# Graph attention on 8 cores: more kept rows, branches and weights on POOL, and the statistics of chunks 1 and 2 turned round

## The diff under test

Four things are changed together. In chunk 0, 44 kept tiles instead of 38 go to POOL, and in chunk 1, 38 instead of 32. POOL makes eight of chunk 0's weights instead of four, and the branch tiles of 8 tiles of chunk 1 and 4 of chunk 2; these used to be ACT's. The branch tile is now 1 or 0 by a strict comparison, and the parts that multiply it are D and minus E, not multiples of both. In chunks 1 and 2 the statistics are no longer 128-column loads of the mask and of the branch tile with 7 columns moving (6 instructions of 7 or 6 columns for a tile of 384 rows, 4 for one of 256). Now the seven parts are loaded, and the whole tile of 384 or 256 columns moves, once for the mask and once for the branch, into one of four 32-row groups of the bank by turns. The bank is cleared first, and at the end ACT copies it, PE turns it with three (or two) small matmuls, and DVE reads the row sums from there. The spreading of chunk 1's tau is moved from tile 60 to tile 62, and all of `scale_h` runs ahead of chunk 0's products.

```diff
-    KEPT_TURNS = ("DPPDP", "DP", 8 * "DPDPD" + 24 * "D")
+    KEPT_TURNS = ("DPPDPPDPPP", "DPPDP", 8 * "DPDPD" + 24 * "D")
+    BRANCH_TURNS = ("A", "AAAPAAAA", "AAAAAAAPAAAAAAAA")
-    TAU_AT = (60, 58)
+    ROWS_COPY_AT = (57, 53)
+    ROWS_TURN_AT = (58, 54)
+    TAU_AT = (62, 58)
-    POOLED = (20, 31, 42, 52)
+    POOLED = (15, 21, 27, 33, 39, 45, 51, 57)
-    SCALED_FIRST = 12
+    SCALED_FIRST = 16
+    CLEAR_AT = 54
...
-            nc.gpsimd.tensor_scalar(minus_D[:, :], D_col, -1.0, None, ALU.mult).then_inc(D_split, 1)
-            three_parts(nc.gpsimd, pool, minus_D[:, :], 1, D_split)
-            nc.gpsimd.tensor_scalar(twice_E[:, :], E_col[:, :], 2.0, None, ALU.mult).then_inc(E_split, 1)
-            three_parts(nc.gpsimd, pool, twice_E[:, :], 4, E_split)
+            three_parts(nc.gpsimd, pool, E_col[:, :], mask_parts, 4, 2, E_split)
+            three_parts(nc.gpsimd, pool, D_col, branch_parts, 0, 0, D_split)
...
+            def branches(c, j):
+                wait_weights(pool, c, j)
+                wait_branch_free(pool, c, j)
+                nc.gpsimd.tensor_scalar(branch_of(c, j), weights_of(c, j)[0], b_col[:, j:j + 1], None,
+                                        ALU.is_gt).then_inc(branch_pool, 1)
+            made = NT
             for c in range(NC):
                 for j in range(NT):
+                    for g in range(made, weights_until(c, j - 1)):
+                        if branch_maker(g // NT, g % NT) == "P":
+                            branches(g // NT, g % NT)
+                    made = weights_until(c, j - 1)
...
-                    if c == 0 and j % 4 == 0 and SCALED_FIRST + j // 4 < NH:
-                        scale_h(SCALED_FIRST + j // 4)
...
+                    if c + 1 < NC and j == ROWS_COPY_AT[c]:
+                        act.wait_ge(stat_done, (c + 2) * NT)
+                        nc.scalar.copy(totals_sb[0:TOTALS, 0:WIDTHS[c + 1]],
+                                       stat_ps[(c + 1) % 2][0:TOTALS, 0:WIDTHS[c + 1]])\
+                          .then_inc(totals_copied, 1)
-                    if c + 1 < NC and j == TAU_AT[c] + 2:
+                    if c + 1 < NC and j == TAU_AT[c] + 1:
                         tau_copy(c + 1)
...
+            def clear(c):
+                if c == 2:
+                    dve.wait_ge(sums_ready, 3)
+                nc.vector.memset(stat_ps[c % 2][:, :], 0.0).then_inc(bank_cleared, 1)
+
+            def turned_sums(c):
+                dve.wait_ge(totals_turned, c)
+                turned = o_ps[:, 0:3 * NRC[c]].rearrange("p (r k) -> p r k", k=3)
+                nc.vector.tensor_copy(rows(sums, c)[:, :, 0], turned[:, :, 0]).then_inc(sums_ready, 1)
+                nc.vector.tensor_copy(rows(sums, c)[:, :, 1], turned[:, :, 1]).then_inc(sums_ready, 1)
+                nc.vector.tensor_copy(rows(count, c), turned[:, :, 2]).then_inc(sums_ready, 1)
...
-                    if c + 1 < NC and j == sums_at[c]:
-                        row_sums(c + 1)
+                    if c + 1 < NC and j == ROWS_TURN_AT[c] + 1:
+                        turned_sums(c + 1)
                         threshold(c + 1)
...
+            def tiled_stats(c, j):
+                if j == 0:
+                    pe.wait_ge(bank_cleared, c)
+                at, w = 64 * (j % 2), WIDTHS[c]
+                stat = stat_ps[c % 2]
+                nc.tensor.matmul(stat[at:at + 7, 0:w], mask_parts[:, j, :], mask_of(c, j),
+                                 start=(j < 2), stop=(j >= NT - 2))
+                nc.tensor.matmul(stat[at + 32:at + 39, 0:w], branch_parts[:, j, :], branch_of(c, j),
+                                 start=(j < 2), stop=(j >= NT - 2)).then_inc(stat_done, 1)
+
+            def turn_totals(c):
+                pe.wait_ge(totals_copied, c)
...
+                for i in range(NRC[c]):
+                    last = nc.tensor.matmul(o_ps[:, 3 * i:3 * i + 3], totals_sb[0:TOTALS, i * P:(i + 1) * P],
+                                            pick[0:TOTALS, :], start=True, stop=True)
+                last.then_inc(totals_turned, 1)
...
+                if c:
+                    tiled_stats(c, j)
+                    return
...
+                    if c + 1 < NC and j == ROWS_TURN_AT[c]:
+                        turn_totals(c + 1)
```

More of the change, by code:

```diff
@@ L88, in factored_attention @@
     STEEPER = float(2 ** 126)
+    JUST_ABOVE = 1 + 2.0 ** -23
     TINY = 1e-30
@@ L124, in factored_attention @@
         mask_parts = sb("mask_parts", [P, NT, 7], bf16)
-        branch_parts = sb("branch_parts", [P, NT, 6], bf16)
-        minus_D = sb("minus_D", [P, NT])
-        twice_E = sb("twice_E", [P, NT])
+        branch_parts = sb("branch_parts", [P, NT, 7], bf16)
+        fold = sb("fold", [P, 32])
+        pick = sb("pick", [P, 3])
+        totals_sb = sb("totals_sb", [P, max(WIDTHS[1:])])
         x_col = sb("x_col", [P, 2, NR])
@@ L170, in factored_attention @@
         SK = 8
+        TOTALS = 32 * 3 + 7
         banks_zeroed = sem("banks_zeroed")
@@ L221, in factored_attention @@
         branch_done = sem("branch_done")
+        branch_pool = sem("branch_pool")
         stat_done = sem("stat_done")
+        pick_ready = sem("pick_ready")
+        bank_cleared = sem("bank_cleared")
+        totals_copied = sem("totals_copied")
+        totals_turned = sem("totals_turned")
         direct_done = sem("direct_done")
@@ L378, in factored_attention, with branch_maker, wait_branch, wait_branch_free @@
         BRANCHED = [g for g in range(NC * NT) if not is_direct(g // NT, g % NT)]
+        def branch_maker(c, j):
+            return BRANCH_TURNS[c][j % len(BRANCH_TURNS[c])]
+        def wait_branch(eng, c, j):
+            same = sum(branch_maker(g // NT, g % NT) == branch_maker(c, j)
+                       for g in BRANCHED if g < c * NT + j)
+            eng.wait_ge(branch_pool if branch_maker(c, j) == "P" else branch_done, same + 1)
+        def wait_branch_free(eng, c, j):
+            n = branches_before(c, j)
+            if n >= NV:
+                eng.wait_ge(stat_done, BRANCHED[n - NV] + 1)
+        def branch_of(c, j):
+            return branch[:, branches_before(c, j) % NV, 0:WIDTHS[c]]
         def wait_weights(eng, c, j):
@@ L391, in weights_until @@
             return min(NC * NT, (c + 1) * NT + j + 1 + LEAD + gain)
-        sums_at = [min(j for j in range(NT) if weights_until(c, j) >= (c + 2) * NT) + SUMS_AFTER
-                   for c in range(NC - 1)]
+        for c in range(NC - 1):
+            assert weights_until(c, ROWS_COPY_AT[c] - 2) >= (c + 2) * NT
         def weights_of(c, j):
@@ L411, in column, with three_parts @@
             return tensor[:, :, i:i + 1].rearrange("p t a -> p (t a)")
-        def three_parts(engine, eng, values, first, done):
+        def three_parts(engine, eng, values, parts, first, spare, done):
             for i in range(3):
-                eng.wait_ge(done, 2 * i + 1)
-                engine.tensor_copy(column(mask_parts, first + i), values).then_inc(done, 1)
+                if i:
+                    eng.wait_ge(done, 2 * i)
+                engine.tensor_copy(column(parts, first + i), values).then_inc(done, 1)
                 if i < 2:
-                    eng.wait_ge(done, 2 * i + 2)
-                    left = rest[:, (first // 3) * 2 + i, :]
-                    engine.tensor_tensor(left, values, column(mask_parts, first + i), ALU.subtract)\
+                    eng.wait_ge(done, 2 * i + 1)
+                    left = rest[:, spare + i, :]
+                    engine.tensor_tensor(left, values, column(parts, first + i), ALU.subtract)\
                           .then_inc(done, 1)
@@ L471, in _ @@
             nc.gpsimd.memset(a3[:, 2:3], 1.0).then_inc(consts_ready, 1)
+            nc.gpsimd.memset(column(branch_parts, 3), 0.0).then_inc(parts_ready, 1)
+            nc.gpsimd.memset(mask_parts[:, :, 0:3], 0.0).then_inc(parts_ready, 1)
             nc.gpsimd.memset(eps_col[:, :], EPS).then_inc(consts_ready, 1)
@@ L484, in _ @@
             pool.wait_ge(b_ready, 1)
-            nc.gpsimd.tensor_scalar(b_steep[:, :], b_col[:, :], -STEEP, None, ALU.mult)\
+            nc.gpsimd.tensor_scalar(b_steep[:, :], b_col[:, :], JUST_ABOVE, -STEEP, ALU.mult, ALU.mult)\
               .then_inc(steep_ready, 1)
+            pool.wait_ge(E_ready, 1)
+            three_parts(nc.gpsimd, pool, E_col[:, :], mask_parts, 4, 2, E_split)
+            nc.gpsimd.tensor_copy(column(mask_parts, 3), valid[:, :]).then_inc(valid_copied, 1)
             pool.wait_ge(D_valid, 1)
-            nc.gpsimd.tensor_scalar(minus_D[:, :], D_col, -1.0, None, ALU.mult).then_inc(D_split, 1)
-            three_parts(nc.gpsimd, pool, minus_D[:, :], 1, D_split)
-            pool.wait_ge(E_ready, 1)
-            nc.gpsimd.tensor_scalar(twice_E[:, :], E_col[:, :], 2.0, None, ALU.mult).then_inc(E_split, 1)
-            three_parts(nc.gpsimd, pool, twice_E[:, :], 4, E_split)
-            nc.gpsimd.tensor_copy(column(mask_parts, 0), valid[:, :]).then_inc(valid_copied, 1)
```

(66 more changed lines are left out.)

## What the kernel has to compute

```python
h = input @ W
e = leaky_relu((h @ a_src)[:, None] + (h @ a_dst)[None, :], negative_slope=0.2)
valid = (adj > 0) & (h.sum(axis=1) != 0)[None, :]
att = softmax(where(valid, e, NEG), axis=1)
att = where(valid, att, 0.0)
L = valid.sum(axis=1)
attention = where(att >= 1e-4, att, 0.0) * L[:, None]
attention = where((att.max(axis=1) > 1e-4)[:, None], attention, 0.0)
x = layernorm(x + elu(h + attention @ h))
```

## Where the time went without the edit

| what | before |
|---|---|
| median time of 3 runs | 236.2 us (234.62 to 236.29) |
| the profiled execution's own time | 235.68 us |
| its span on the slowest core | 233.9 us |
| PE matmul busy | 197.9 us (85%) |
| DVE busy | 195.4 us (84%) |
| ACT busy | 153.8 us (66%) |
| POOL busy | 127.1 us (54%) |
| chain that ended last: PE `products` | 34% of the span |
| chain that ended last: DVE `weights` (L800) | 18% of the span |
| DVE waiting for the last statistics (L818), 2 times | 1.8 us |
| ACT waiting for the spread tau (L612), once | 6.3 us |
| DVE waiting for the copied tau (L811), once | 1.3 us |

### Its profile

The page is one execution under the profiler, slowest core; times in us unless marked ns, Lnnn a source line. Parts: engine busy times, 40 slices in busy tenths (PEclk is TensorE's granted clock), DMA queues, the critical chain, the costliest instruction groups (busy, mean ns, idle before and its releaser), DMA issues.

```text
span 233.9 us, 4608 instructions; the slowest of 8 cores (230.2 to 233.9 us)
## 1 busy us (share of the span) xinstructions
PE 197.9 (85%) x1623; PEld 129.6 (55%) x1623; DVE 195.4 (84%) x463; ACT 153.8 (66%) x314; POOL 127.1 (54%) x166
## 2 busy tenths in 40 slices
PE   8698539899986299899999979999999699999900
PEld 7013439766435256566655646665656358888800
DVE  2003799999999999999999899999999776999560
ACT  2012889875777599799999689898999227800020
POOL 1015856997232089878778556676675636900000
PEclk9999967999996569999999999999999979999975
DMA  3998999999399927736754533843400002000100
GB/s 65 288 345 135 151 157 170 166 138 157 57 177 142 170 43 136 137 50 104 128 95 79 91 50 58 137 71 55 88 0 1 0 3 90 1 0 5 65 7 28
DMA packets 6798, 22.46 MB, mean 96 GB/s; under 512 B 1008, under 2 KB 1520, under 8 KB 6768
## 3 DMA queue, kind: packets, MB, share of 16 engines
q0 software_dynamic: 4608, 16.78, 44.4%
q1 hardware_dynamic: 2160, 5.31, 7.2%
HBM read 38.34 MB, written 0.52 MB: 166 GB/s over the span
## 4 chain that ended last, share of the span: by engine, by line
PE 38%; DVE 33%; DMA 9%; issue 7%; POOL 4%; ACT 3%; SPq 2%; DVEq 0%; ACTq 0%
PE acc_ps L1239 34%; DVE q_sb L800 18%; DVE mask L700 7%; DMA q_sb<-in_xT 5%; DMA mask<-in_adjT 5%; POOL q_sb L514 3%; DVE q_sb L811 2%; PE stat_ps L1192 2%; PE stat_ps L1184 2%; ACT branch L604 1%; POOL mask L467 1%; SPq L431 1%; ACT above L643 1%; DVE tau_sb L836 1%; DVE tau_sb L839 1%
## 5 line engine op out<-in xcount | busy, mean ns | idle before, releaser
L1239 PE MATMUL acc_ps<-q_sb,hD 128*128 128x384 f32 (+1 forms) x384 | 123.6, 469 | 3.5 <-DVE q_sb L811 2.0
L604 ACT ACTIVATE branch<-q_sb,b_steep 128x384 bf16<-128x384 f32 (+1 forms) x178 | 95.3, 568 | 22.5 <-DVE q_sb L800 22.1
L514 POOL TENSOR_TENSOR q_sb<-q_sb,above 128x384 f32<-128x384 f32 (+1 forms) x86 | 77.0, 909 | 39.2 <-ACT above L643 38.1
L800 DVE SCALAR_TENSOR_TENSOR q_sb<-rho_ps,b_col,mask 128x384 f32<-128x384 f32 (+1 forms) x188 | 97.0, 558 | 0.2
L1239 PEld LDWEIGHTS acc_ps<-q_sb,hD 128*128 128x128 f32 x384 | 70.3, 193 | 37.8 <-POOL q_sb L514 10.2
L643 ACT ACTIVATE above<-tau_row,E_steep 128x384 bf16<-128x384 f32 (+1 forms) x86 | 49.0, 582 | 1.0 <-POOL q_sb L514 0.2
L1184 PEld LDWEIGHTS stat_ps<-mask_parts,mask 128*128 128x128 bf16 x512 | 29.0, 98 | 35.8 <-ACT branch L604 21.9
L1184 PE MATMUL stat_ps<-mask_parts,mask 128*128 128x7 bf16 (+1 forms) x512 | 31.9, 168 | 16.2 <-ACT branch L604 15.8
L467 POOL DMA_DIRECT2D mask<-in_adjT x32 | 21.2, 672 | 31.0 <-DMA q_sb<-in_xT 15.1
L811 DVE SCALAR_TENSOR_TENSOR q_sb<-tau_ps,E_even,q_sb 128x256 f32<-128x256 f32 (+1 forms) x74 | 35.3, 517 | 1.3 <-ACT tau_row L612 1.3
L700 DVE TENSOR_SCALAR mask<-mask 128x1536 bf16<-128x1536 bf16 (+2 forms) x32 | 29.1, 908 | 1.5 <-DMA mask<-in_adjT 1.5
(11 more groups left out here) (125 smaller groups left out, 111.2 us busy)
## 6 DMA issues: line engine op xcount, KB each, us to landing
mask<-in_adjT POOLq DMA_DIRECT2D x16, 384.0 KB, 8.5
mask<-in_adjT POOLq DMA_DIRECT2D x8, 768.0 KB, 8.1
q_sb<-in_xT SPq DMA_DIRECT2D x8, 512.0 KB, 10.4
mask<-in_adjT POOLq DMA_DIRECT2D x8, 512.0 KB, 5.3
q_sb<-in_x_own SPq DMA_DIRECT2D x1, 512.0 KB, 3.2
out_dram<-q_sb SPq DMA_DIRECT2D x2, 192.0 KB, 2.4
out_dram<-q_sb SPq DMA_DIRECT2D x1, 128.0 KB, 2.5
W_sb<-in_W SPq DMA_DIRECT2D x1, 64.0 KB, 1.9
```

Source lines behind the costliest of these rows:

```text
L514: nc.gpsimd.tensor_tensor(place, place, above[:, m % NB, 0:WIDTHS[c]], ALU.mult)\
L604: nc.scalar.activation(branch[:, n % NV, 0:WIDTHS[c]], weights_of(c, j)[0], ACT.Sigmoid, bias=b_steep[:, j:j + 1], scale=STEEP).then_inc(b ...
L800: nc.vector.scalar_tensor_tensor(out=place, in0=rho_ps[c % 2][:, 0:WIDTHS[c]], scalar=b_col[:, j:j + 1], in1=mask_of(c, j), op0=ALU.max, o ...
L1239: nc.tensor.matmul(acc_ps[c % 2][:, 0:WIDTHS[c]], hD[:, j, :], weights_of(c, j)[0], start=(j == 0), stop=(j == NT - 1)).then_inc(mm_done, 1)
```

## Measured

Slower: a run takes 4.3% more time than it did.

The changed kernel takes 246.1 us (median of four, 245.25 to 247.17) against 235.6 us before on the same chip: a ratio of 1.043, 95% interval 1.039 to 1.047. It is slower by 4.3%, where 232 us were forecast. A few executions of any kernel run some per cent longer with one die at a lower clock (one of seven of the kernel before took 248.5 us), and the ratios here are of the others.

A forecast was written before the change was run, and what follows sets the result against it. The prediction took DVE and PE together to bound the kernel while chunks 0 and 1 are multiplied. From 236.2 us it took 2 (chunk 0's stage), 3 (chunk 1's), 1 (first stage), added 1.7 (hand-over): about 232 us, range 227 to 238.

The forecast's parts named there:

- POOL's load in chunk 0's stage: POOL, chunk 0's stage: 38 us busy of 47, plus six kept tiles and eight branches, less four scalings: 44.7 us.
- nearly full: POOL in chunk 0's stage, at 44.7 us of work, taken to limit that stage's gain to 2 us at most.
- The hand-over: Row sums pass over ACT and PE before DVE, and PE meets chunk 2's tau later: costs 1 to 2 us.
- The first stage: The stage up to the first tau: forecast to gain about 1 us.
- PE's statistics: PE, four tiles: 24 short instructions of 0.6 us become eight of 384 columns, overlapping, about 0.6 us or less.
- The strongest way to a slower kernel: Long statistics matmuls don't run side by side on PE: some 250 us; chance of any slower kernel 0.16.
- DVE's relief: DVE loses kept tiles and weights, gains small work: 7 to 8 us off, 3.6 in each of chunks 0 and 1.

## Looking back

### Why the prediction was wrong

The main cause of the slower kernel is that POOL was given more than chunk 0's stage holds. That stage went from 57.6 to 67.4 us with POOL busy 44.6 and then 56.0 us, and giving the 12 branch tiles back to ACT, with all else as changed, took the kernel from 246.1 to 238.7 us. The second cause is the new way of the row sums from PE to DVE, over a copy by ACT and a turning matmul: the new statistics with POOL's work as before took 241.6 us against 235.6 to 236.0 us, and that way alone, put into the kernel before, took 241.4 us. The new dealing of kept tiles and weights earned 2.9 us against this (241.6 to 238.7 us).

- **POOL's load in chunk 0's stage was mis-sized.** The forecast put it at 44.7 us of work in a stage of 47 us, called POOL nearly full, and took from that only that the stage would gain no more than 2 us. Two terms of that sum were too small. POOL's work before the change was taken as 38 us, where the trace has 39.9 us of the 47. And a branch tile was priced at 0.66 us, from an operation that writes f32; on the chip a branch tile, f32 in and bf16 out with a comparison, took 1.31 us on average over the eight of 384 rows. With these two the same sum gives, by estimate, 39.9 + 5.8 + 10.5 - 4.4 = 51.8 us, more than the 47 us. The stage lost 9.8 us where a gain of 2 was forecast; some 6 us of these are POOL's, as it took 61.5 us with the branches on ACT. The Trainium skill, in "GPSIMD Engine Reference", section "Engine selection", calls one-input elementwise work on this engine roughly line-rate and two-input work about twice as slow as on VectorE. By that the one-input comparison should be the cheaper one. The trace doesn't agree for this operation: with one input it took 1.31 us, while the multiply with two inputs (f32 and bf16) took 0.96 us, and the measurement decides.

- **What a full POOL does was left out.** The forecast let a nearly full POOL only limit the gain. POOL works in order and serves the others: from 84 to 141 us of the changed kernel, where it was busy 51.8 of 57 us, PE's weight load waited for it 25 times (14.7 us), PE stood idle 5.4 us, and DVE then waited 4.3 us for PE, whose tiles it may not overwrite. In the kernel before, with POOL busy 39.9 of 47 us, the weight load waited 12 times (6.6 us), PE stood idle about 1 us, and DVE never waited for PE.

- **The hand-over was mis-sized.** The forecast gave the way of the row sums over ACT and PE 1 to 2 us; it cost 4.3 to 5.7 us (240.2 us with tau spread from the old tile, 241.4 and 241.6 us with tau spread two tiles later, against 235.9 us). It was priced as if only tau came later. But it lies where nothing else can run: with the new statistics alone DVE stops in order until the sums are there (1.9 us before chunk 1's and 3.2 us before chunk 2's, 0.5 and 1.3 us before the change), and all it would have made meanwhile is missing behind it, on ACT and then on PE.

- **The first stage was judged the wrong way round.** The time up to the first tau was forecast about 1 us shorter. The first tau came 2.5 us later on the slowest core, and 3.8 us later on the mean of the eight. ACT waited 12.2 us for weights made by POOL, in seven waits, and with four instead of eight weights on POOL, and four scalings moved out of the first stage, the first tau came 2.0 us sooner on the mean. With the new statistics alone it was still 1.8 us later than before the change; what those come from no run separates.

- **PE's statistics were right.** The forecast had eight matmuls of 384 columns at about 0.6 us or less for four tiles, if they run side by side; they started four at a time and took 0.43 us against about 0.6 us. The strongest way to a slower kernel that was named, long matmuls that don't overlap, did not come; the kernel got slower by another way. The Trainium skill, in "TensorE: Matmul & The Clock Gate", section "Part 3: Packing small matmuls — row/col tiling", has matmuls at different 32-column positions run concurrently a few ns apart, and the trace agrees (starts of 131.18, 131.19, 131.19 and 131.19 us). The gain on PE shows nowhere in the time, as PE waits in that stretch.

- **DVE's relief was right in part.** Six kept tiles fewer were to shorten chunk 1's stage by about 3 us; it went from 51.5 to 49.1 us. With the kept tiles dealt as before, and the branches on POOL, it took 54.2 us. In chunk 0's stage, where 2 us were to be gained, POOL set the pace and nothing of it shows. In the whole kernel DVE was to be relieved of 7 to 8 us and was busy only 1.6 us less (195.4 to 193.8 us): the kept tiles took 7.1 us less and the weights 1.8, but the same 32 comparisons that make the masks took 34.3 instead of 29.1 us.

### What to carry to other kernels

Price an operation by a row with the same output type and kind of operation; a neighbour on the same engine with another output type was off by two here. When work moves to a less busy engine, add up its load for each stage from measured rows and hold it against the stage as it is: here 51.8 us of work against 47. An engine whose tiles others wait for in order holds them up before it is busy all the time. And measure several moves apart, as three parts of one edit here earned 2.9 us, cost 7.4 and cost 5.7 us. A cheaper form of a sum that must pass two more engines before the next step can read it pays, at each stage's end, with the idle time of all that hangs on it.

### What the hardware showed that was not expected

DVE's comparison that makes a mask and POOL's elementwise operations slow each other. The comparison of a 128 x 3072 bf16 mask takes 0.94 us at its shortest; in the kernel before, those of 0.94 and 0.95 us in chunk 0's stage lie nearly all beside a transfer that POOL issues. In the changed kernel one of them lasted 4.11 us, and the timeline shows POOL at work through most of it:

```profile
110.80 1.78 POOL L544 TENSOR_TENSOR q_sb<-q_sb,above 128x384 f32<-128x384 f32 x2
...
111.68 4.11 DVE L745 TENSOR_SCALAR mask<-mask 128x3072 bf16<-128x3072 bf16 x1
...
112.53 0.60 POOL L498 DMA_DIRECT2D mask<-in_adjT  x1
113.16 1.79 POOL L544 TENSOR_TENSOR q_sb<-q_sb,above 128x384 f32<-128x384 f32 x2
...
116.34 1.14 ACT L644 ACTIVATE branch<-q_sb,b_steep 128x384 bf16<-128x384 f32 x2 [3.59 <-DVE q_sb L842]
...
118.07 0.92 POOL L544 TENSOR_TENSOR q_sb<-q_sb,above 128x384 f32<-128x384 f32 x1 [3.11 <-ACT above L683]
```

POOL's last operation ends at 114.95 us, and the mask 0.84 us later, as if it had begun only then. That it waited until POOL's run of operations was over is a reading of these times, not shown by a run. ACT had nothing to do for 3.6 us, and POOL itself stood still for 3.1 us behind it. The mean of the eight such masks was 1.09 us before, 1.56 us after, 1.11 us with the branches on ACT and 1.74 us with four scalings more on POOL: the more POOL has to do, the longer they take. It goes the other way too: POOL's multiply, 0.9 us mostly, took 1.60 us from 121.20 us on, where a mask had begun at 120.96 us. The Trainium skill, in "GPSIMD Engine Reference", section "Key points", says that this engine shares its SBUF interfaces with VectorE and contends with those of its instructions that run in a mode of two ports or have two SBUF inputs; the trace agrees that there is contention, for this mask, which has one input (4.11 against 0.94 us). Which mode the mask ran in the trace doesn't say. Such a mask of over 4 us came in three of the eight cores (240.3 to 243.2 us), and a core without it took 242.8 us, so it is a part of POOL's cost at most. How much of the 7.4 us is this and how much POOL's own time was not separated by a run.
